# First attention's projections: the rotation's sums on GpSimd, ScalarE's copies tile by tile

### What is the reference?

```python
qkv = x @ w_qkv                       # 512 x 768: 512 q, 128 k, 128 v
# rotation of q and k, for each pair of neighbouring elements
x1, x2 = x[..., 0::2], x[..., 1::2]
r1 = x1 * cos - x2 * sin
r2 = x1 * sin + x2 * cos
x = jnp.stack([r1, r2], axis=-1).reshape(x.shape)
# then causal softmax(q k^T / 4) v, and out @ w_o
```

### Which lines change?

The two sums of a tile go from VectorE's queue to GpSimd's; VectorE starts the products of tile i once the sums of tile i-2 are done, since there are two product buffers. ScalarE copies tile i's values, then the turned keys and queries of tile i-1. The load of ScalarE's table for Exp and Ln goes from the start of the heads' block to ScalarE's start.

```diff
             dve.tensor_copy(m.causalb[:], m.causal_add[:]).then_inc(bf_ready, 1)
-            dve.wait_ge(rot_zero, 1)
             for i in range(TT):
                 dve.wait_ge(projected, i + 1)
+                if i >= 2:
+                    dve.wait_ge(rotated, 2 * (i - 1))
...
-                dve.wait_ge(multiplied, 4 * (i + 1))
-                out = rot[:, i, :, 0:HD0].rearrange("p h (j e) -> p h j e", e=2)
-                of_head = lambda n: prod[:, i % 2, n].rearrange("p (h j) -> p h j", j=HD0 // 2)
-                dve.tensor_tensor(out[:, :, :, 0], of_head(0), of_head(1), ALU.subtract).then_inc(rotated, 1)
-                dve.tensor_tensor(out[:, :, :, 1], of_head(2), of_head(3), ALU.add).then_inc(rotated, 1)
...
             loads_scalar(act)
+            act.preload_act_table_set(EXP_LN)
             act.wait_ge(v_zero, 2)
-            for i in range(TT):
+
+            def move_v(i):
                 act.wait_ge(multiplied, 4 * (i + 1))
                 act.activation(a.v[:, i, :, 0:HD0], ...)
-            for i in range(TT):
+
+            def move_turned(i):
                 act.wait_ge(k_turned, i + 1)
                 act.activation(a.kT[:, :, i * P:(i + 1) * P], ...)
                 act.wait_ge(q_turned, 2 * i + 1)
                 act.activation(a.qT[:, 0:4, i * P:(i + 1) * P], ...)
+
+            move_v(0)
+            for i in range(1, TT):
+                move_v(i)
+                move_turned(i - 1)
+            move_turned(TT - 1)
...
             pool.memset(a.v[:, :, :, HD0:HD0 + 1], 1.0).then_inc(v_zero, 1)
+            pool.wait_ge(rot_zero, 1)
+            for i in range(TT):
+                pool.wait_ge(multiplied, 4 * (i + 1))
+                out = rot[:, i, :, 0:HD0].rearrange("p h (j e) -> p h j e", e=2)
+                of_head = lambda n: prod[:, i % 2, n].rearrange("p (h j) -> p h j", j=HD0 // 2)
+                pool.tensor_tensor(out[:, :, :, 0], of_head(0), of_head(1), ALU.subtract).then_inc(rotated, 1)
+                pool.tensor_tensor(out[:, :, :, 1], of_head(2), of_head(3), ALU.add).then_inc(rotated, 1)
...
-            act.preload_act_table_set(EXP_LN)
             for u in range(NU + 3):
```

### Where does the old version spend its time?

How to read it: one execution, slowest core, us unless ns; L and a number is a source line. 1 busy time by engine, 2 the same in 40 slices (tenths; PEclk the granted TensorE clock), 3 DMA queues, 4 the chain that set the end, 5 groups by cost and what they waited for, 6 DMA issues and landing times. The chain is left out here.

```text
span 1329.3 us, 20116 instructions
## 1 busy us (share of the span) xinstructions
PE 1188.6 (89%) x6224; PEld 896.4 (67%) x6224; DVE 835.5 (63%) x1465; ACT 689.1 (52%) x1450; POOL 780.9 (59%) x638
## 2 busy tenths in 40 slices
PE   7899785879999999999976999999999999999834
PEld 4676342657777777777755787777777777777623
DVE  2476464656877768668676747474646464656587
ACT  0476120446447265373525847575757575757432
POOL 1690037427778696696408948484848585856160
PEclk9699897889999999999987999999999999999957
DMA  9100000202212122221014011111101010200010
GB/s 354 60 2 2 1 1 0 71 26 71 72 52 86 60 70 71 71 71 39 32 69 177 9 40 40 34 46 32 47 24 55 18 61 16 63 0 32 0 36 32
DMA packets 29336, 67.80 MB, mean 51 GB/s; under 512 B 4656, under 2 KB 6384, under 8 KB 26736
## 3 DMA queue, kind: packets, MB, share of 16 engines
q1 hardware_dynamic: 27856, 64.51, 14.9%
q10 hardware_dynamic: 1440, 2.79, 0.6%
HBM read 66.04 MB, written 1.25 MB: 51 GB/s over the span
## 5 line engine op out<-in xcount | busy, mean ns | idle before, releaser
L76 PE MATMUL ps<-xT_hi,mx_win_hi 128*128 128x512 f32 x320 | 137.0, 428 | 4.4 <-DVE mx_xc L1177 4.4
L91 POOL TENSOR_TENSOR mx_win_hi<-mx_win,zero 128x512 fp32r<-128x512 f32 x84 | 95.1, 1132 | 60.3 <-DMA mx_win<-in_win 60.2
L77 PE MATMUL ps<-xT_rest,mx_win_hi 128*128 128x512 f32 x320 | 127.0, 397 | 0.0
L78 PE MATMUL ps<-xT_hi,mx_win_rest 128*128 128x512 f32 x320 | 126.8, 396 | 0.0
L93 POOL TENSOR_TENSOR mx_win_rest<-mx_win,mx_win_hi 128x512 fp32r<-128x512 f32 x84 | 122.2, 1454 | 6.6
L1177 DVE SCALAR_TENSOR_TENSOR mx_xc<-ps,mx_convw,mx_xc 128x510 f32<-128x510 f32 x144 | 107.1, 745 | 29.0 <-ACT mx_xc L1073 17.3
L1669 DVE CUSTOM_DVE_ANT_0 xa_neg<-ps,xa_nmask 128x512 f32<-128x512 f32 x128 | 88.2, 690 | 58.1 <-PE ps L78 55.6
L1585 ACT ACTIVATE xa_prob<-xa_neg,xa_nmax 128x512 f32<-128x512 f32 x128 | 92.5, 723 | 52.7 <-DVE xa_nmax L1669 52.3
L1652 DVE TENSOR_TENSOR xa_neg_rest<-xa_neg,xa_sq_hi 128x512 fp32r<-128x512 f32 x48 | 51.1, 1065 | 82.7 <-ACT xa_sq_hi L1570 82.7
L1682 DVE TENSOR_TENSOR xa_probT_rest<-ps,xa_probT_hi 128x512 fp32r<-128x512 f32 x128 | 87.6, 684 | 15.4 <-ACT xa_probT_hi L1595 15.0
L1398 POOL TENSOR_TENSOR xa_prob<-xa_prob,xa_rden 128x512 f32<-128x512 f32 x64 | 66.7, 1043 | 37.6 <-DVE xa_rden L1675 37.6
(11 more groups left out here) (293 smaller groups left out, 3430.2 us busy)
## 6 DMA issues: line engine op xcount, KB each, us to landing
mx_win<-in_win SPq DMA_DIRECT2D x80, 256.0 KB, 2.6
xa_win<-in_xwin SPq DMA_DIRECT2D x48, 256.0 KB, 2.6
xa_wout<-in_xwout SPq DMA_DIRECT2D x8, 1024.0 KB, 4.8
mx_wout<-in_wout SPq DMA_DIRECT2D x7, 1024.0 KB, 4.8
ctx<-in_ctx SPq DMA_DIRECT2D x1, 2048.0 KB, 13.7
xa_ctxT<-in_ctxT SPq DMA_DIRECT2D x2, 1024.0 KB, 7.5
wqkv<-in_wqkv ACTq DMA_DIRECT2D x4, 384.0 KB, 7.3
xT<-in_xT SPq DMA_DIRECT2D x4, 256.0 KB, 7.3
```

Of the source, the lines that this page charges most:

```text
L76: pe.matmul(out, a_hi, b_hi, start=start and n == 0, stop=False)
L77: pe.matmul(out, a_hi, b_lo, start=False, stop=False)
L78: last = pe.matmul(out, a_lo, b_hi, start=False, stop=stop and n == len(terms) - 1)
L91: pool.tensor_tensor(hi, x, m.zero[:].to_broadcast([P, x.shape[-1]]), ALU.add).then_inc(cut, 1)
```

### How long did it take before?

| what | value |
|---|---|
| median of 3 runs | 1331.23 us (1328.45 to 1332.80) |
| the profiled execution | 1331.06 us, span 1329.3 us |
| mean granted TensorE clock | 0.949 |
| busy: PE / DVE / ACT / POOL | 1188.6 / 835.5 / 689.1 / 780.9 us |
| first table load of ScalarE (L290) | starts 27.85 us, 1.28 us |
| second table load of ScalarE (L470) | starts 42.77 us, 1.28 us |
| first matmul of the heads' block (L354) | starts 42.81 us |

### What happened to the run time?

New time over old: 0.9949, so faster.

| | before | after |
|---|---|---|
| median | 1331.73 us (6 runs, 1328.45 to 1334.80) | 1323.74 us (6 runs, 1321.52 to 1327.37) |
| profiled execution, span | 1329.3 us | 1322.3 us |
| VectorE's first product starts | 26.08 us | 25.70 us |
| last sum of the rotation ends | 36.27 us | 34.44 us |
| VectorE's last copy of queries ends | 42.49 us | 36.80 us |

A unit is a group of heads whose scores are worked on together; there are 24, and a "maximum" is VectorE's reduction over the scores of one unit, which marks its start here. The ratio is 0.9949, with a 95% interval of 0.9932 to 0.9966: 6.8 us less, between 4.5 and 9.1. The two medians themselves are 8.0 us apart. The kernel is faster.

What follows compares the result with a forecast made beforehand. The first layer's projection block was taken as bound by a chain, not one busy engine. Its end near 37.4 us instead of 42.49 saves 5.1 us, expected to reach the kernel's end: 1326.2 us, range 1321.0 to 1330.5.

Steps and rivals of the forecast that it cites:

- a block's saving: First layer's projection block: ends near 37.4 us and not at 42.49, 5.1 us saved, between 3.8 and 5.9.
- The chain, not a busy engine, bounds the block: First layer's projection block: keys' first copy waits behind four value copies, so 34 of 40 transposes run from 35.97 us.
- An engine half as fast ends the sums earlier: Projection block: GpSimd's eight sums, 0.8 to 0.92 us each, run from about 27.85 to 34.3 to 35.3 us.
- No slowdown by sharing: Projection block: the forecast names no such slowdown; GpSimd's eight sums run almost back to back just behind VectorE's first products.
- The tail behind the last sum: Projection block's end: two transposes, keys' copy, four transposes, VectorE's 0.69 us copy; about 2.3 us at full clock, 3.2 at half.
- The table load was already hidden: ScalarE's start: the table load goes into its wait there and was already hidden; no saving was given for it.
- The clock's price: TensorE from 47 to 63 us: granted clock 0.50 to 0.54 costs some 4.5 us; spread transposes may shorten or move it.
- The other side: Heads' stage: transposes trickle, low clock holds through more of it, a second such stretch costs 6 us; gives 1332 us.

### Why was the prediction right, and where it was off?

The main cause: ScalarE no longer makes all four copies of values ahead of the first copy of keys, and the rotation's sums are off VectorE's queue. With both, the first layer's projection block took 11.10 us and not 16.41 from VectorE's first product to its last copy, and the kernel took 6.8 us less (4.5 to 9.1). With both kernels filled with extra matmuls, so that TensorE's clock stayed at 2.4 GHz in the next stage (the heads, in 24 units), they differed by 5.9 us there, at its first unit and at its sixth; 0.5 of it is an earlier first product. The forecast of 1326.2 us lay 2.5 us above the measured 1323.74, with a block's saving close to the one forecast and a price of the clock that was too low.

**The chain, not a busy engine, bounds the block.** Right. It was said that ScalarE's four value copies hold back the first copy of keys, so that 34 of 40 transposes run late. With the order of the copies changed alone, the block took 12.62 us; with the sums on GpSimd alone, 14.39 us. The order gave 3.8 us, the sums 2.0, both 5.3. What the prediction didn't name is that the wait also cost clock: behind 5.48 us of idle time the 34 transposes began at 1.2 GHz, stayed there for 2.8 us, and took 5.79 us where the estimate for full clock is 4.7. All four kernels with the old order have this low clock in the block (3.4 to 6.8 us of it), and none of the four with the new order has. The forecast took this in without naming it, since it set a tail at full clock against the measured end of the block before: about 1.1 of its 5.1 us came by luck.

**An engine half as fast ends the sums earlier.** Right. A sum of 128x320 was estimated at 0.8 to 0.92 us on GpSimd and took 0.87, against 0.49 on VectorE; the sums were to start at 27.85 us (the first sum before started at 27.80) and started at 27.53; the last was put at 34.3 to 35.3 us and ended at 34.44, where it had ended at 36.27. The products of the next tile run under the sums of this one. The Trainium skill (GPSIMD Engine Reference, section 4.1, Engine selection) advises VectorE for an elementwise add, since GpSimd is about twice as slow with two inputs. The trace agrees on the price (sums 0.83 us apart on GpSimd, 0.41 on VectorE), but the engine that the block waited for was VectorE, with 1.7 us of products and 0.8 of sums for each tile.

**No slowdown by sharing.** VectorE's products took 0.49 us before and after, with GpSimd reading and writing beside them. The Trainium skill (SBUF — State Buffer, section SBUF: two separate sides) has VectorE and GpSimd lock one port pair against each other when VectorE reads two inputs from SBUF, or runs in a two-port fast mode. The trace agrees as far as it goes: the products read one input from PSUM and weren't held up. The eight sums, which do read two from SBUF, are no longer on VectorE. Elsewhere in the kernel before, the same four VectorE operations of a norm, from SBUF to SBUF (128x512), took 1.91 us with GpSimd idle (at 154.4 us) and 5.22 us beside GpSimd's two-input operations (at 213.8 us). So the 0.49 us here don't carry over to every pair of operations.

**The tail behind the last sum.** It was put at 2.3 us at full clock and measured 2.36 (34.44 to 36.80). The block's end was put at 37.4 us and came at 36.80; 0.38 us of the difference is a first product that started earlier.

**The table load was already hidden.** Right: with it put back into the next stage the block took 11.10 us and the kernel 1323.73, against 1323.74 with the whole change. The load alone gave 1329.10 us, 1.9 less than its neighbours of before, without anything in its block that would give it.

**The clock's price was under-sized, and this is the step that failed.** The prediction saw a low clock of 16 us at the start of the heads and priced it at 4.5 us from counts of matmuls in 4 us, and added nothing for it to the sum, as if it were the same before and after. In the profiled executions it was 17.0 us long before and 13.7 after, and units 0 to 5 took 20.15 and 17.93 us. Held at 2.4 GHz by eight matmuls more in these units and five ahead of them, they took 13.8 us in both kernels. So the low clock costs 6.3 us before and 4.1 after in that stretch, and the 2.2 us between them are why the saving in the trace had grown from 5.7 us at the first unit to 7.9 at the sixth. The count that the price was taken from (36 matmuls against 50) came from the end of the stretch; the windows at its start had 14 to 19 matmuls, of other shapes. Like against like, a unit's eight score matmuls (16x256) took 2.08 us at the low clock and 1.13 in the filled kernel. The Trainium skill (TensorE: Matmul & The Clock Gate, section What's actually happening) calls the throttled state the default, which activity releases. The fillers agree: more matmuls, less time.

**The other side didn't come.** It was feared that spread transposes would let the low clock hold longer and cost 6 us; it held 3.3 us less in the heads (13.7 and 17.0 us), and the 3.4 us of it in the block before were gone.

**What stays open.** The 2.2 us don't follow the block. With the order alone the units took 20.23 us, with the table load alone, and a block no shorter, 17.67 us, and with the sums alone 17.77. What they follow is when the clock came back: it did so 18.4 and 18.7 us behind the first maximum in the two kernels with 20.2 us, and 13.0 to 13.7 us behind it in the four with 17.7 to 18.0, whether it had been low for 10.2 us or for 13.7. What decides that moment isn't shown, with one trace of each kernel. Over the whole kernel there is somewhat less of the low clock after the change: the mean granted clock was 0.948 over 34 executions of the kernel before, and 0.952 over ten with the new order and sums (six of the changed kernel, four with the table load put back), about 11 us less of low clock; the two profiled executions were alike, 0.949 and 0.948. Among the 34, ten us more of low clock went with some 0.9 us more time, so by this estimate it is about 1 us of the whole saving. For lack of precision the whole kernel's ratios don't rank the parts: order, sums and table load alone all measured 0.9984 to 0.9986, with intervals of 0.1% each way, while their blocks differ by 4.6 us.

### What carries over to other kernels?

Where a stage is a chain of tiles through several engines, look for the one queue whose program order makes a late tile's work a condition of an early tile's; putting copies in tile order was worth 3.8 us here by itself, and costs nothing. Such a wait can also let TensorE's clock fall, so that the late work is slow as well as late. Work may go to an engine half as fast if it comes off the engine that all wait for and the slower one still keeps pace. Judge such a change by the stage's own end in the trace: executions of the one kernel before had a mean granted clock from 0.944 to 0.954 and took 1326.5 to 1334.05 us, a spread as large as the whole effect.

### What did the runs show of the hardware?

TensorE's clock fell to 1.2 GHz and stayed there for 10 to 17 us while the profile counts TensorE as 4.00 of 4 us busy in most windows of the stretch, on score matmuls that use 16 rows and on transposes and products of 128 and 32 columns. Thirteen matmuls of 128x512 in bf16, about 0.2 us each, placed where it waited, kept it at 2.4 GHz, and cut 4.1 and 6.3 us from the stretch. Ahead of it, the clock had fallen in the projection block behind a TensorE that was idle for 5.48 us, and in the kernel with the sums alone 1.3 us into the train that followed an idle time of 3.11 us; with idle times of at most 1.21 us there, in the kernel with the order alone, it did not fall. From unit 5 to the last the same stage ran at 1.00 without them, in the kernels before and after.
